# Graph-attention layer on one core: setup loads reordered, edge tables made by GpSimd

## The chip, the cores and the metric

The kernel runs on one core of a Trainium2 chip. The metric is device time in microseconds (us). Engines are named as in the profile: PE (TensorE matmul), PEld (TensorE weight load), DVE (VectorE), ACT (ScalarE), POOL (GpSimd), SP (SyncE, which here only issues DMAs).

## The reference

One graph layer over N = 100,000 nodes with 256 features and E = 25,000 edges sorted by their target `dst`. Every node is normalised and clipped, four weight matrices give queries, keys, values and a skip term, each edge gets a softmax weight among the edges with the same target, and a gate mixes the aggregate with the skip term.

```
h = jnp.maximum(_layernorm(x), 0.0)
q, k, v = h@Wq+bq, h@Wk+bk, h@Wv+bv          # 4 heads of 64
score = einsum('ehd,ehd->eh', q[src], k[dst]) / sqrt(64)
a = exp(score - segment_max(score, dst)[dst]);  sa = a / segment_sum(a, dst)[dst]
rst = segment_sum(v[src] * sa[..., None], dst)
skip = h @ Wskip + bskip
gate = sigmoid(concat([skip, rst, skip - rst]) @ Wg + bg)
rst = gate * skip + (1 - gate) * rst
return x + prelu(_layernorm(rst) * ln_scale + ln_bias)
```

## The kernel before

**Three stages.** The setup loads weights and edge indices and computes derived tables. The node stage goes over 196 blocks of 512 nodes and computes the row that a node without edges has (`rst` is zero there). The edge stage goes over 50 groups (49 of edges, one for targets that straddle partitions), each of 4 edges in each of 128 partitions. It gathers `x[src]` and `x[dst]`, computes attention and scatters the rows of nodes that have edges over the ones that the node stage wrote.

**Order.** Every engine runs its own instruction stream, written by hand; semaphores join them. `steady` emits node steps 0 to 7 as straight code, then a loop, then a straight tail, so a Python integer `k` marks a step outside the loop. In DVE's step `k` come: statistics of block k+3 (`x_stats`, L539), two halves of the scaling of block k (L624), the last combination of block k-3 (L629), `x_bias(k+3)` (L552), and the rows of block k-1 (L640). POOL's step `k` makes reciprocal roots for block k+3 and block k-1 (`rsqrts`, L416: an add and a power), which DVE needs for `x_bias(k+3)` and L640, and from step 4 on it issues a DMA that adds x to the rows. ACT normalises block k+2 (L1059) and squares block k's projections (L1090). PE transposes block k+1 (L1258) and projects block k (L1271).

**Setup of DVE**, in its order: `x_stats` of blocks 0 and 1; a wait for all 19 weight and bias DMAs (`loaded`, NLOAD, L673); node weights `wd_sb` and their bias, split in three bf16 parts (L675 to L668, `setup_done` 1, which PE's first projection waits for); `x_bias` of blocks 0 and 1; `x_stats` of block 2; small constants (L695 to L701); a wait for the edge indices; 27 instructions of edge tables (L708 to L739: equality flags of neighbouring targets `eq_next`, `in_head`, `cont`, and the tables `rows_idx`, `meta`), with `x_bias(2, 2)` among them; the value weights and their bias (L741 to L753, `split_bias` again, `setup_done` 2, needed by the edge stage); the tables `fix_mask` and `fix_same` for targets that straddle partitions, from flags and keys that PE transposes (L1285, L1286). Each of these instructions waits for the one before it (`chain`). Then step 0.

**Setup of SP**, in its order: x blocks 0 and 1, the 19 weight and bias DMAs in one list (L338 to L348), seven DMAs of edge indices into `nat` (L369 to L374; `nat` and its float form `nat_f` lie in the buffer `vs`, under which name the profile shows them), x blocks 2 to 4 (L377), then its steps, each of which loads a block five ahead (L356) and stores a finished one (L364).

## Time and profile before

| | us |
|---|---|
| median of 3 runs (lowest, highest) | 2234.18 (2233.61, 2235.39) |
| the profiled execution, its own time | 2230.95 |
| its span, first to last instruction | 2229.3 |
| start of DVE's node step 0 in it | 51.42 |
| mean granted TensorE clock | 0.979 |

The span is what the trace covers. A row of a timeline gives the start, the duration, the engine, the line, the operation with its output and inputs, how many instructions are merged, and in brackets how long the engine had been idle and what released it. The 40 slices of the page show DVE at 6 tenths in the first slice and 9 in nearly all others of the node stage.

### The profile page before, as it was taken

What the parts mean: (1) busy time and instruction counts of PE and PEld (TensorE: products, weight loads), DVE (VectorE), ACT (ScalarE), POOL (GpSimd) and SP (SyncE); (2) the same over time, 40 slices, a digit from 0 to 9 for tenths busy, and PEclk for the clock granted to TensorE, in tenths of its full rate; (3) what the DMA queues carried; (4) which work ended last, traced back from release to release, by engine and by line L of the source; (5) the groups of instructions that cost most, each with busy time, mean ns of one, the idle gap of its engine ahead of it and who ended that gap; (6) DMA issues with size and microseconds to landing.
All of it is one profiled execution on the core that took longest, in us unless ns stands there. A gap on an engine that the chain in (4) does not pass through costs nothing. (4 is left out here: it accounts for less than half of the span.)

```text
span 2229.3 us, 41016 instructions
## 1 busy us (share of the span) xinstructions
PE 2036.2 (91%) x9837; PEld 1437.4 (64%) x9837; DVE 2079.6 (93%) x6479; ACT 1801.8 (81%) x4784; POOL 1285.4 (58%) x1364
## 2 busy tenths in 40 slices
PE   2999999999999999999996999999999999999980
PEld 1666666666666666666664666666666666666650
DVE  6899999999999999999996699999999999999985
ACT  2999999999999999999996566666766667676662
POOL 1344444444444444444676477777777777777733
PEclk9999999999999999999998999999999999999995
DMA  4599999999999999999998223333333333333320
GB/s 143 122 270 270 270 266 273 269 267 270 273 264 275 267 270 267 278 264 269 292 290 224 85 83 110 108 110 106 110 107 98 107 112 107 107 108 107 104 70 30
DMA packets 124713, 413.59 MB, mean 186 GB/s; under 512 B 22312, under 2 KB 23894, under 8 KB 124610
## 3 DMA queue, kind: packets, MB, share of 16 engines
q0 software_dynamic: 57072, 177.94, 37.8%
q1 hardware_dynamic: 67538, 234.61, 27.6%
q14 instruction: 79, 0.65, 0.1%
q8 instruction: 24, 0.39, 0.1%
HBM read 260.26 MB, written 155.87 MB: 187 GB/s over the span
## 5 line engine op out<-in xcount | busy, mean ns | idle before, releaser
L1271 PE MATMUL y_ps<-wd_sb,hTe 128*128 128x257 f32 x3136 | 788.0, 393 | 0.0
L1271 PEld LDWEIGHTS y_ps<-wd_sb,hTe 128*128 128x128 f32 x3136 | 564.7, 190 | 148.9 <-issue 83.9
L1059 ACT ACTIVATE xn<-xt,xbias,rsqrt 128x256 f32<-128x256 f32 x784 | 404.6, 587 | 26.4 <-DVE xbias L558 25.5
L418 POOL TENSOR_TENSOR rsqrt<-moments,guard 128x8 f32<-128x8 f32 (+1 forms) x200 | 39.4, 197 | 605.6 <-DVE moments L549 598.1
L420 POOL TENSOR_TENSOR rsqrt<-rsqrt,nhalf 128x8 f32<-128x8 f32 (+1 forms) x200 | 327.7, 1639 | 15.7
L1090 ACT ACTIVATE prodT<-y_ps 128x256 f32<-128x256 f32 x784 | 286.2, 370 | 8.0 <-PE y_ps L1271 7.8
L544 DVE BATCH_NORM_STATS2 xstats<-xt 128x6 f32<-128x256 f32 x784 | 273.9, 411 | 7.2 <-DMA xt<-in_x 7.2
L513 POOL DMA_INDIRECT out_rows<-ut,idx_b x200 | 249.4, 1247 | 53.9 <-issue 53.9
L1162 ACT COPY vs<-y_ps 128x528 f32<-128x528 f32 x197 | 117.4, 596 | 191.5 <-PE y_ps L1342 112.5
L624 DVE TENSOR_TENSOR wy<-y_ps,lns_bc 128x514 f32<-128x514 f32 x392 | 247.3, 672 | 8.5 <-ACT prodT L1090 8.4
L476 POOL DMA_INDIRECT xsrc<-in_x,idx_b x200 | 214.5, 1073 | 65.1 <-issue 62.4
L483 POOL DMA_INDIRECT xt<-in_x,idx_b x200 | 216.1, 1080 | 60.6 <-issue 60.6
L1258 PE MATMUL hT_ps<-ident,xn 128*128 128x128 f32 x1568 | 204.8, 274 | 28.0 <-ACT xn L1059 28.0
L1267 PE MATMUL y_ps<-bias,ones 3*128 3x257 bf16 x784 | 152.9, 274 | 83.1 <-DVE wy L624 83.1
L1329 PE MATMUL y_ps<-wv_sb,hTe 128*128 128x264 f32 x788 | 228.1, 412 | 0.0
L1069 ACT ACTIVATE hTe<-hT_ps 128x512 f32<-128x512 f32 x392 | 212.0, 599 | 5.3 <-PE hT_ps L1258 5.3
L1258 PEld LDWEIGHTS hT_ps<-ident,xn 128*128 128x128 f32 x1568 | 184.7, 142 | 48.3 <-issue 27.9
L1332 PE MATMUL y_ps<-wskip_sb,hTe 128*128 128x257 f32 x788 | 203.3, 380 | 0.0
L1315 PE MATMUL qk_ps<-hTe,wq_sb 128*128 128x512 f32 x392 | 188.9, 604 | 0.0
L1315 PE MATMUL qk_ps<-hTe,wk_sb 128*128 128x512 f32 x392 | 184.2, 592 | 0.0
L1329 PEld LDWEIGHTS y_ps<-wv_sb,hTe 128*128 128x128 f32 x788 | 133.4, 189 | 55.7 <-issue 42.9
L1267 PEld LDWEIGHTS y_ps<-bias,ones 3*128 3x128 bf16 x784 | 42.7, 92 | 194.7 <-DVE wy L624 128.4
(185 smaller groups left out, 3932.2 us busy)
## 6 DMA issues: line engine op xcount, KB each, us to landing
xt<-in_x SPq DMA_DIRECT2D x196, 512.0 KB, 6.8
ut<-in_x POOLq DMA_DIRECT2D x100, 512.0 KB, 7.1
out_rows<-ut SPq DMA_DIRECT2D x100, 512.0 KB, 5.8
vs<-in_x POOLq DMA_DIRECT2D x96, 512.0 KB, 7.1
out_rows<-vs SPq DMA_DIRECT2D x96, 512.0 KB, 5.7
states<-acc SPq DMA_DIRECT2D x49, 536.0 KB, 3.4
xsrc<-in_x,idx_b POOLq DMA_INDIRECT x200, 3.1
xt<-in_x,idx_b POOLq DMA_INDIRECT x200, 2.9
```

The costliest lines, as they stand in the source:

```text
L420: nc.gpsimd.tensor_tensor(rsqrt2[:, b, lo:hi], rsqrt2[:, b, lo:hi], nhalf[:, lo:hi], ALU.pow).then_inc(rsqrt_ready, 1)
L476: nc.gpsimd.indirect_dma_start(out=xsrc[:, j % XR, r * F:(r + 1) * F], out_offset=None, in_=x[:, :], in_offset=bass.IndirectOffsetOnAxis(a ...
L483: nc.gpsimd.indirect_dma_start(out=xt[:, (j + FIRST_SLOT) % XS, r * F:(r + 1) * F], out_offset=None, in_=x[:, :], in_offset=bass.IndirectO ...
L513: nc.gpsimd.indirect_dma_start(out=out[:, :], out_offset=bass.IndirectOffsetOnAxis(ap=idx_b[:, (j - 4) % EU, 2 * R + r:2 * R + r + 1], axi ...
L544: last = nc.vector.bn_stats(xstats[:, b, r, :], xt[:, j % XS, r * F:(r + 1) * F])
L624: nc.vector.tensor_tensor(wy[:, j % 2, sl, :], y_ps[:, sl, 0:F + 1], lns_bc[:, None, :].to_broadcast([P, 2, F + 1]), ALU.mult).then_inc(ys ...
L1059: last = nc.scalar.activation(xn[:, b, r * F:(r + 1) * F], xt[:, j % XS, r * F:(r + 1) * F], ACT.Identity, bias=xbias[:, b, r:r + 1], scal ...
L1090: nc.scalar.activation(sq_scr[:, r, :], y_ps[:, r, 0:F], ACT.Square, scale=F ** -0.5, accum_out=moments[:, j % 2, R + r, 1:2]).then_inc(ys ...
L1258: last = nc.tensor.transpose(hT_ps[:, half, q * P:(q + 1) * P], xn[:, b, c * P:(c + 1) * P], ident[:, :])
L1271: last = nc.tensor.matmul(y_ps[:, r, 0:F + 1], hT[:, b, (C * r + c) * P:(C * r + c + 1) * P], wd_sb[:, c, :], start=False, stop=(c == C - 1))
L1315: last = nc.tensor.matmul(qk_ps[:, side, :], weights[:, c, m * P:(m + 1) * P], hTe[:, j % 2, 2 * side + c, :], start=(c == 0), stop=(c == ...
L1329: nc.tensor.matmul(vs_ps[:, r % 2, 0, 0:HV], hTe[:, j % 2, c, r * P:(r + 1) * P], wv_sb[:, c, :, :].rearrange("p h v -> p (h v)"), start=F ...
```

## The change

- **SP** loads in another order: x blocks 0 and 1; what the node weights need (`loaded`, now 6 DMAs); x blocks 2 to 4; what the value weights and the node rows need (`late_loaded`, 5 DMAs); what only the edge stage needs (`edge_loaded`, 8 DMAs). The edge-index DMAs leave SP.
- **POOL** issues the seven edge-index DMAs, after its roots for blocks 0 and 1, and makes the edge tables with its own instructions: parts 0 and 1 around the roots of block 2, parts 2 to 6 at the end of node steps 1 to 5. Equality is computed with a subtract and a `max`/`add` pair (keys are sorted). The cross-partition flags and keys go through two small DRAM tensors (two stores in part 2, two broadcast loads in part 3) in place of PE transposes.
- **DVE** keeps the weights alone. `x_bias` of blocks 0 and 1 comes before the wait for `loaded`, the value weights come right behind `x_stats(2, 2)`, and `x_bias(2, 2)` and the constants behind them. Three small instructions for `fix_idx` move to the point between node stage and edge stage.
- **PE** loses three transposes and the wait for DVE's flags. PE, ACT and DVE wait for `edge_loaded` at the start of the edge stage; ACT's first `edge_copy` waits for `head_indexed`.

```diff
 # SP
+for c in range(C): wskip_sb[:, c] <- w_skip                       # loaded
 gate_rows <- w_gate                                               # loaded
-for c: wskip_sb, wq_sb, wk_sb, wv_sb;  bskip, bv, lns, lnb, alpha, bgate;  bq_col, bk_col   # loaded
+bskip_bc, bgate_bc, lns_bc                                        # loaded
+for k in range(2, AHEAD):
+    sp.dma_start(xt[:, k, :], block_rows(x, k)).then_inc(x_loaded[k], 16)
+wv_sb x2, bv_bc, lnb_bc, alpha_bc                                 # late_loaded
+wq_sb x2, wk_sb x2, bq_col x2, bk_col x2                          # edge_loaded
-sp.wait_ge(table_step, 1);  7 DMAs nat <- src, dst                # edges_loaded
-for k in range(2, AHEAD): xt[:, k] <- x
 # POOL, in step(k, j)
+                if isinstance(k, int) and 1 <= k <= 5:
+                    edge_tables(k + 1)
 # POOL, before its steps
-            for k in range(3):
+            for k in range(2):
                 pool.wait_ge(xmv_ready, k + 1)
                 rsqrts(k, k % 2, 0, R)
+            7 DMAs nat <- src, dst                                # edges_loaded
+            edge_tables(0)
+            pool.wait_ge(xmv_ready, 3)
+            pool.wait_ge(xn_ready, 1)
+            rsqrts(2, 0, 0, R)
+            edge_tables(1)
             steady(pool, step, 0, BLOCKS + 4, MAIN - 2)
 # POOL, new
+            def same_key(out, lower, upper):
+                chain(nc.gpsimd.tensor_tensor(out, lower, upper, ALU.subtract))
+                chain(nc.gpsimd.tensor_scalar(out, out, -1.0, 1.0, ALU.max, ALU.add))
+            def edge_tables(part):
+                if part == 0: 5 memsets; wait edges_loaded; nat_f; in_head; fix_cont
+                if part == 1: eq_next; cont
+                if part == 2: end_keys, end_flags -> DRAM (2 DMAs); row = eq_next + in_head
+                if part == 3: wait ends_stored; fix_seq, key_row <- DRAM (2 DMAs); row = row * SKIP_ROW + key
+                if part == 4: rows_idx (3 wide, 1 narrow); fix_keys (3 narrow)
+                if part == 5: 2 narrow; meta, one per head (4 wide); meta (1 wide)
+                if part == 6: wait ends_loaded; fix_mask; fix_same x2 -> table_ready
 # DVE
             x_stats(0, 0)
             x_stats(1, 1)
+            x_bias(0, 0)
+            x_bias(1, 1)
             dve.wait_ge(loaded, 16 * NLOAD)
 ...
             split_bias(WB['d'], BW)
-            x_bias(0, 0)
-            x_bias(1, 1)
             x_stats(2, 2)
-            constants; wait edges_loaded; edge tables with x_bias(2, 2) inside
+            dve.wait_ge(late_loaded, 16 * NLATE)
             value weights; split_bias(0, WB['d'])
-            fix_mask, fix_same
+            x_bias(2, 2)
+            constants
             steady(dve, step, 0, BLOCKS + 3)
+            dve.wait_ge(table_ready, 1);  reduce_sum, tensor_copy, tensor_tensor -> fix_idx, head_indexed
 # PE
-            pe.wait_ge(table_step, 2);  3 transposes -> table_ps_ready
```

**DVE between the node weights and the value weights.** Before, from the last instruction of the node weights (`bias`) on; `xbias` is the bias of the normalised block, `vs` the edge keys:

```order
L668 SCALAR_TENSOR_TENSOR bias<-ut,ident,wy 3x257
L558 SCALAR_TENSOR_TENSOR xbias<-moments,rsqrt 128x4 x2
L544 BN_STATS xstats<-xt 128x6 x4
L547 MEMSET wait_mark 128x1
L549 BN_AGGR moments<-xstats 128x2 x4
L695 TENSOR_SCALAR negalpha_bc<-alpha_bc 128x1
L696 TENSOR_SCALAR onemalpha_bc<-alpha_bc 128x1
```

Now, at the same place:

```order
L751 SCALAR_TENSOR_TENSOR bias<-ut,ident,wy 3x257
L627 BN_STATS xstats<-xt 128x6 x4
L630 MEMSET wait_mark 128x1
L632 BN_AGGR moments<-xstats 128x2 x4
L780 COPY wskip_sb<-wd_sb 128x1
L781 TENSOR_TENSOR setup_scr<-wv_sb,g_bc 128x256
```

The value weights (L780 on) follow the statistics of block 2 at once; constants and tables are gone from between them.

**DVE ahead of node step 0** (which begins with the statistics of block 3). Before:

```order
L668 SCALAR_TENSOR_TENSOR bias<-ut,ident,wy 3x528
L757 MEMSET fix_mask 4x257
L759 TENSOR_SCALAR fix_mask<-qk_ps 4x128 x2
L762 TENSOR_SCALAR fix_same<-qk_ps,vs 128x128
L763 TENSOR_SCALAR fix_same<-qk_ps,vs,fix_keys 128x128
L544 BN_STATS xstats<-xt 128x6 x4
```

Now:

```order
L751 SCALAR_TENSOR_TENSOR bias<-ut,ident,wy 3x528
L641 SCALAR_TENSOR_TENSOR xbias<-moments,rsqrt 128x4
L796 TENSOR_SCALAR negalpha_bc<-alpha_bc 128x1
L797 TENSOR_SCALAR onemalpha_bc<-alpha_bc 128x1
L798 MEMSET wv_sb 128x8
L799 MEMSET acc 128x268
L800 MEMSET seg_max 128x20
L802 TENSOR_REDUCE head_sel<-ident 128x1 x2
L627 BN_STATS xstats<-xt 128x6 x4
```

The bias of block 2 and the constants stand where the `fix` tables stood.

**POOL in node step 4**, from the roots to the roots of the next step. Before:

```order
L418 TENSOR_TENSOR rsqrt<-moments,guard 128x8
L420 TENSOR_TENSOR rsqrt<-rsqrt,nhalf 128x8
L438 DMA ut<-in_x 128x1024
L418 TENSOR_TENSOR rsqrt<-moments,guard 128x8
L420 TENSOR_TENSOR rsqrt<-rsqrt,nhalf 128x8
```

Now:

```order
L423 TENSOR_TENSOR rsqrt<-moments,guard 128x8
L425 TENSOR_TENSOR rsqrt<-rsqrt,nhalf 128x8
L443 DMA ut<-in_x 128x1024
L549 CAST rows_idx<-fix_keys 128x1
L550 TENSOR_SCALAR fix_keys<-vs 128x1
L552 TENSOR_SCALAR meta<-vs 128x49x4 x4
L553 COPY meta<-vs 128x49x4
L423 TENSOR_TENSOR rsqrt<-moments,guard 128x8
```

Part 5 of the tables (two narrow and five wide instructions) lies behind the DMA and ahead of the next roots.

## Rows read from the trace of the kernel before

**Rows 1.** Windows table: window, length, busy PE, PEld, DVE, ACT, POOL, PEclk, DMA, GB/s

```profile
300.00:600.00 300.00, 280.01 (x1437) 206.91 (x1438) 296.80 (x872) 296.95 (x872) 140.55 (x156) 1.00 0.99 269
```

**Rows 2.** Timeline of DVE in the setup, up to its node step 0

```profile
16.72 0.06 DVE L675 MEMSET lns_bc<- 128x1 f32 x1 [8.95 <-DMA bk_col<-in_L_gnn_bk]
...
25.15 0.48 DVE L668 SCALAR_TENSOR_TENSOR bias<-ut,ident,wy 3x257 bf16<-3x257 bf16 x1
...
28.73 1.41 DVE L544 BATCH_NORM_STATS2 xstats<-xt 128x6 f32<-128x256 f32 x4 [2.96 <-DMA xt<-in_x]
...
30.47 0.12 DVE L695 TENSOR_SCALAR negalpha_bc<-alpha_bc 128x1 f32<-128x1 f32 x1
...
32.01 0.27 DVE L708 CAST vs<-vs 128x198 f32<-128x198 int32 x1
32.31 0.36 DVE L709 TENSOR_TENSOR vs<-vs 128x196 f32<-128x196 f32 x1
...
40.12 0.15 DVE L741 COPY wskip_sb<-wd_sb 128x1 f32<-128x1 f32 x1
...
49.65 0.27 DVE L757 MEMSET fix_mask<- 4x257 f32 x1
...
51.42 1.41 DVE L544 BATCH_NORM_STATS2 xstats<-xt 128x6 f32<-128x256 f32 x4
```

**Rows 3.** Timeline of SP in the setup: start and time of the issue

```profile
3.69 0.66 SPq L342 DMA_DIRECT2D wv_sb<-in_L_gnn_Wv  x1
...
9.60 0.43 SPq L345 DMA_DIRECT2D bgate_bc<-in_L_gnn_bg  x1
```

**Rows 4.** DMA issues: KB each, median us to landing (first two from one-issue windows)

```profile
wv_sb<-in_L_gnn_Wv SPq DMA_DIRECT2D x1, 128.0 KB, 5.6
...
bgate_bc<-in_L_gnn_bg SPq DMA_DIRECT2D x1, 0.5 KB, 5.5
...
ut<-in_x POOLq DMA_DIRECT2D x100, 512.0 KB, 7.1
...
xt<-in_x,idx_b POOLq DMA_INDIRECT x200, 2.9
```

**Rows 5.** Timeline of POOL: root of block 1, then the roots in node steps 2 to 6

```profile
8.13 1.01 POOL L420 TENSOR_TENSOR rsqrt<-rsqrt,nhalf 128x4 f32<-128x4 f32 x1
...
65.65 0.20 POOL L418 TENSOR_TENSOR rsqrt<-moments,guard 128x8 f32<-128x8 f32 x1 [7.12 <-DVE moments L549]
...
71.17 0.20 POOL L418 TENSOR_TENSOR rsqrt<-moments,guard 128x8 f32<-128x8 f32 x1 [3.60 <-ACT xn L1059]
...
77.97 0.20 POOL L418 TENSOR_TENSOR rsqrt<-moments,guard 128x8 f32<-128x8 f32 x1 [4.89 <-DVE moments L549]
78.25 1.64 POOL L420 TENSOR_TENSOR rsqrt<-rsqrt,nhalf 128x8 f32<-128x8 f32 x1
...
83.74 0.19 POOL L418 TENSOR_TENSOR rsqrt<-moments,guard 128x8 f32<-128x8 f32 x1 [2.79 <-DVE moments L549]
...
89.50 0.19 POOL L418 TENSOR_TENSOR rsqrt<-moments,guard 128x8 f32<-128x8 f32 x1 [2.93 <-DVE moments L549]
```

**Rows 6.** Groups of POOL by form: busy us, mean ns of one

```profile
L483 POOL DMA_INDIRECT xt<-in_x,idx_b x200 | 216.1, 1080 | 60.6 <-issue 60.6
...
L408 POOL TENSOR_SCALAR_AFFINE_SELECT ident<-ident 128x128 f32<-128x128 f32 x1 | 0.3, 292 | 0.2 <-POOL fix_idx L406 0.2
```

**Rows 7.** Windows table for PE alone: window, length, PE busy, PEclk, DMA share, GB/s

```profile
50.00:53.80 3.80, 0.00 (x0) 0.50 0.00 0
```

**Rows 8.** Timeline of PE: projections of block 1, first and second half

```profile
54.41 3.80 PE L1271 MATMUL y_ps<-wd_sb,hTe 128*128 128x257 f32 x8
...
58.58 2.00 PE L1271 MATMUL y_ps<-wd_sb,hTe 128*128 128x257 f32 x8
```

**Rows 9.** Timeline of DVE: step 4 of the node stage, first edge group

```profile
78.99 1.27 DVE L629 SCALAR_TENSOR_TENSOR ut<-neg,onemalpha_bc,ut 128x1024 f32<-128x1024 f32 x1
...
1215.69 0.75 DVE L774 SCALAR_TENSOR_TENSOR prodT<-qk_ps,bq_col,kT 128x512 f32<-128x512 f32 x1 [4.87 <-ACT kT L1151]
```

More of the change, by code:

```diff
@@ L230, in gnn_layer @@
         row_ready = sem("row_ready")
-        NLOAD = 7 + 6 * C
+        NLOAD = 4 + C
+        late_loaded = sem("late_weights_loaded")
+        NLATE = 3 + C
+        edge_loaded = sem("edge_weights_loaded")
+        NEDGE = 4 * C
+        rows_made = sem("bias_rows_made")
+        split_step = sem("split_step")
         e_stats_ready = sem("e_stats_ready")
@@ L496, in e_step @@
                 if e_fix(i, -1):
+                    pool.wait_ge(head_indexed, 1)
                     for b in range(2):
@@ L1147, in edge_keys @@
                 n = 2 * g + m
+                if not e_past(g, -1) and m == 0:
+                    act.wait_ge(edge_loaded, 16 * NEDGE)
                 act.wait_ge(e_qk_ps_ready, n + 1)
@@ L1153, in edge_copy @@
             def edge_copy(g, j, r):
+                if not e_past(g, -1) and r == 0:
+                    act.wait_ge(head_indexed, 1)
                 if isinstance(g, int) and g == 2 and r == 0:
```

171 lines of the change are left out of this document (94 added, 77 removed).

## The prediction, made before the changed kernel ran

> **What bounds the kernel now.** I read the windows table first, for what paces the node stage: in a stretch of 300 us DVE and ACT are both busy for 99%, POOL for 47% [rows 1]. DMA's busy share is as high there, but DVE's statistics hardly wait for x blocks after the setup, so the pace is set by DVE and ACT, and a later or earlier first step moves the whole node stage as a block, and the edge stage behind it. Then I read DVE's timeline of the setup [rows 2], because there nothing is in steady state: DVE's step 0 starts at 51.42 us, and up to then DVE is the engine that everyone waits for. So the question is how much sooner DVE can start step 0, and whether POOL, which gets the removed work, becomes late.
>
> **DVE's setup, before, cut into pieces** [rows 2]. A wait for the weights until 16.72; node weights until 25.63 (25.15 + 0.48), that is 8.9 us; the two block biases, until about 25.8; a wait of 2.96 us for x block 2, until 28.73; its statistics, 1.74 us until 30.47; constants, 1.5 us until 32.01; edge tables, 8.1 us until 40.12; value weights, 9.5 us until 49.65; `fix` tables, 1.8 us until 51.42.
>
> **The wait for the weights.** It ended with the last of 19 DMAs. Now it needs x blocks 0 and 1 (1024 KB) and 896 KB of weights: 1920 KB up to `lns_bc`. Before, the DMA at the same place in bytes was the first `wv_sb` (1024 + 384 + four times 128 = 1920 KB): issued at 3.69, landed 5.6 us later, at 9.3 [rows 3, 4]. The one-word broadcast `bgate_bc` took 5.5 us from its issue at 9.60 [rows 3, 4]; it is now the seventh DMA behind x, issued near 4, and so lands near 9.6. I take 9.9. Bounds: 9.3, and 11 if the issues fall behind by 1.2 us. Saved: 16.72 - 9.9 = 6.8 us. The two block biases lie in this wait now (the root of block 1 is done at 9.14 [rows 5]), which saves 0.2.
>
> **The wait for x block 2** (2.96 us) came from the edge DMAs that stood ahead of it on SP. It now ends at 2432 KB in SP's order. At the node stage's 269 GB/s [rows 1], 263 KB per us, the 512 KB behind the 1920 land near 11.2, and DVE asks for it at 9.9 + 8.9 = 18.8. All of the 2.96 us goes. `late_loaded` is complete at 3968 KB: 9.3 + 2048/263 = 17.1. It is asked for at 20.5: hidden, with 3.4 us to spare for the one-word `alpha_bc` and for the edge indices that POOL loads beside it.
>
> **Tables.** The edge tables leave DVE but for `x_bias(2, 2)` (0.1 of it): 8.0 us. The `fix` tables: 1.8 us. Three of the 27 table instructions reappear between the stages, under 1 us at the tables' mean of 0.3 us each; DVE waits 4.87 us for ACT in the first edge group [rows 9], so they are hidden, and so is ACT's new wait for them. PE's three transposes cost nothing on the path.
>
> **Sum for the start of step 0**: 6.8 + 0.2 + 2.96 + 8.0 + 1.8 = 19.7 us. Read forwards: 9.9 + 8.9 + 1.74 + 9.5 + 0.1 + 1.5 = 31.7 for the start of step 0, against 51.42.
>
> **POOL ahead of step 0.** Its new work must leave the roots of block 2 ready when DVE reaches `x_bias(2, 2)`, at 30.1. From 9.14 on: seven DMA issues at 1.1 us each (the mean of an indirect gather, the nearest row with a similar count of rows [rows 6]) until 16.8; five memsets of some 1.6 us in the shadow of the landing; landing of the last between 2.9 us (a gather) and 7.1 us (512 KB) after its issue [rows 4], so 20 to 24, I take 21.5. Then six instructions. No row shows a POOL instruction that reads 196 elements per partition. The nearest is the select over 128, 0.29 us [rows 6]; DVE's own instruction at that width takes 0.36 [rows 2], and I bound POOL at twice that, 0.72. I take 0.5 for a wide one and 0.2 for a narrow one [rows 5], with 0.08 between them because each waits for the last. That makes 3 x 0.58 + 3 x 0.28 = 2.6, until 24.1, and the roots (0.2 + 1.0) until 25.4. Spare: 4.7 us. Part 1 (2.6 us) is done near 28, before the first step's roots. I cost this at nothing; if the landing comes 5 us later the excess is on DVE's path one to one. The DMA issues stand only before POOL's own table work and the roots of block 2; nothing else is queued behind them.
>
> **POOL in steps 1 to 5.** The idle times before the roots are 7.12, 3.60, 4.89, 2.79 and 2.93 us [rows 5]; these are what parts 2 to 6 may use. Part 2: two DMA issues and one wide, 2.2 + 0.6 = 2.8. Part 3: 2.2 + 2 x 0.58 = 3.4. Part 4: 3 x 0.58 + 4 x 0.28 = 2.9. Part 5: 5 x 0.58 + 2 x 0.28 = 3.5, that is 0.7 too long. Part 6: 3 x 0.58 = 1.7. Only part 5 makes DVE wait: 0.7 us, with bounds 0 (wide at 0.29: 2.4 us) and 1.8 (wide at 0.72: 4.6 us). The wait for the DRAM round trip in part 3 begins a step after the stores, and that in part 6 three steps after the loads: nothing.
>
> **The Trainium skill on such work.** "GPSIMD Engine Reference", 3.1, gives an elementwise add of 2048 numbers 4497 ns on GpSimd against 2293 on VectorE, about twice. By that alone a wide two-input instruction would be near my upper bound, and the loss 1.8 instead of 0.7 us. No row of this trace shows that width on POOL.
>
> **TensorE's clock.** Ahead of block 1's projections PE had idled for 11 us, the granted clock was 0.50 (1.2 GHz) [rows 7], and the first eight matmuls took 3.80 us instead of 2.00 at the full clock [rows 8]. Now the transposes of block 2 come right ahead of these projections, not long before them, so the clock may rise sooner. ACT is the other limit there: it now has the normalisation, the squares and the clipping of neighbouring blocks back to back. Gain between 0 and 1.5 us; I take 0.7.
>
> **Total**: 19.7 - 0.7 + 0.7 = 19.7 us. The profiled execution took 2230.95, so it would take 2211.3; the median of 2234.18 lies 3.2 us above it, which I keep: 2214.5.
>
> **Rival A, the order in which transfers land.** Edge indices compete with SP's loads, or `loaded` comes at 11: POOL's roots for block 2 or DVE's first weights are late by 1 to 8 us. Against it: 4.7 us of spare, and the queue empties near 24. For it: the edge DMAs cover 127 partitions with short rows, and on SP their issues took so long that x block 2 was 3 us late [rows 2]. Price: gain 12 to 17, time 2217 to 2222.
>
> **Rival B, DVE slows down while POOL computes.** Wide POOL instructions in steps 1 to 5 sum to 14 x 0.5 = 7 us; if DVE stood still for the part of them that meets its two-input instructions, I price it at half, 3.5 us: 2218. What the trace shows: DVE's combination over 1024 elements, at 78.99, runs inside POOL's power of 1.64 us from 78.25, and takes 1.27 us [rows 5, 9]. Had it waited for the power's end at 79.89, it would have ended 0.9 us later. This speaks against the rival, but those POOL operands are eight elements wide.
> "SBUF — State Buffer", in its section on the two separate sides, says that DVE instructions with two SBUF inputs and GpSimd instructions that read SBUF hold one port pair as an exclusive lock for the whole instruction. By that rule this rival would be the forecast; the trace so far does not agree with it.
>
> **Rival C, slower than before.** POOL's cost per element is steep: its power takes 1.64 us for eight elements against 1.01 for four [rows 5], 0.16 us per element. If the table instructions ran on such a path, they would be the setup's bound. There are 21 wide ones. Their cover is 4.7 + 0.5 x 21 = 15 us and the spare of the steps (4.3 + 0.2 + 2.0 + 1.2 = 8), about 23 in all; with the 19.7 gained, the kernel is slower once 21 wide ones exceed 43 us, that is above 2.0 us each. At 3 us each: 20 us slower, 2254. Against it: the add of eight elements takes the same 0.2 us as that of four, and the select of 128 takes 0.29.
>
> **Rival D, no change.** The node stage is paced by DMA after all (0.99 busy [rows 1]) and takes the gain back. Against it: no waits of DVE for x there. Time 2230 to 2238.
>
> **Chances.** Forecast (gain 17.5 to 22) 0.66; A 0.14; B 0.10; more gain than 22 0.03; C 0.03; D 0.04. What a measurement of this kernel can tell from no change is about 0.2%, 4.5 us. Faster by more than that: 0.93, within it: 0.04, slower: 0.03. The forecast's own range is 2212 to 2217; with A and B it reaches 2220, and it ends at 2211.5 below (`loaded` at 9.3, no loss in part 5, the clock gain in full).
>
> **What would show it.** In the changed trace: DVE's step 0 at 31.7 (each us later is a us of time); its first weight instruction at 9.9, released by a DMA of `lns_bc` or `bgate_bc`; no idle time before the statistics of block 2 nor before `wskip_sb`; no idle time before `x_bias(2, 2)`, or A is right; POOL's wide instructions at 0.3 to 0.7 us; DVE waiting for POOL's roots in step 5 only, by under 2 us; L640's and L629's successors in steps 1 to 5 as long as before (0.48 and 1.27), or B is right. Wrong would be a DVE wait on roots in several steps, or a node stage that takes longer per step than before.

## Result, and the profile after

The changed kernel took 2218.61 us (median of 6, 2217.73 to 2221.36) beside 2234.33 us of the kernel before (median of 6, 2232.78 to 2235.39): ratio 0.9931, 95% interval 0.9918 to 0.9944, a gain of 15.7 us. The forecast was 2214.5 us, within 2211.5 to 2220. The gain is real, and 4 us smaller than forecast: it lies inside the wide range, and below the 17.5 to 22 us that the forecast gave for itself without a rival. In two later sessions the ratio was 0.9947 (0.9933 to 0.9960) and 0.9941 (0.9927 to 0.9955); a part of this kernel's executions takes 2221 to 2224 us with a mean granted clock of 0.979 or 0.980, the others 2217.7 to 2219.4 with 0.981, and the median moves with their mix. The profiled execution took 2217.73 us, its span is 2216.0.

VectorE's timeline of the setup, after (start, time, engine, line, operation; what it waited for in brackets). It answers to [rows 2] and, for the root of block 1, to [rows 5]:

```profile
9.06 0.16 DVE L641 SCALAR_TENSOR_TENSOR xbias<-moments,rsqrt 128x4 f32<-128x4 f32 x1 [1.36 <-POOL rsqrt L425]
10.23 0.06 DVE L760 MEMSET lns_bc<- 128x1 f32 x1 [1.01 <-DMA lns_bc<-in_L_gnn_ln_scale]
...
11.89 0.35 DVE L766 TENSOR_SCALAR wd_sb<-wskip_sb,wmean 128x256 f32<-128x256 f32 x1
...
13.38 0.65 DVE L766 TENSOR_SCALAR wd_sb<-wskip_sb,wmean 128x256 f32<-128x256 f32 x1
...
19.50 1.39 DVE L627 BATCH_NORM_STATS2 xstats<-xt 128x6 f32<-128x256 f32 x4
...
21.22 0.12 DVE L780 COPY wskip_sb<-wd_sb 128x1 f32<-128x1 f32 x1
...
24.81 0.50 DVE L792 COPY pos<-bv_bc 3x256 f32<-3x256 f32 x1
...
30.99 0.14 DVE L641 SCALAR_TENSOR_TENSOR xbias<-moments,rsqrt 128x4 f32<-128x4 f32 x1
...
32.62 1.41 DVE L627 BATCH_NORM_STATS2 xstats<-xt 128x6 f32<-128x256 f32 x4
```

The wait for weights ends at 10.23 instead of 16.72, nothing waits before the statistics of block 2 (19.50) nor behind them, and step 0 starts at 32.62 instead of 51.42: 18.80 us gained. Three instructions are longer than elsewhere: the second L766 took 0.65 us for the first one's 0.35, L792 0.50 for 0.28 (L753 in the kernel before), and L751, at 18.95, 0.62 for 0.48 (L668 before). GpSimd's timeline of the same stretch, the roots of node step 2, and node steps 4 and 5:

```profile
8.97 0.77 POOL L564 DMA_DIRECT2D vs<-in_src  x1
...
12.86 1.02 POOL L516 MEMSET meta<- 128x1050 f32 x1
...
18.29 0.35 POOL L522 CAST vs<-vs 128x198 f32<-128x198 int32 x1 [3.53 <-DMA vs<-in_dst]
18.72 0.57 POOL L504 TENSOR_TENSOR vs<-vs 128x196 f32<-128x196 f32 x1
19.39 0.94 POOL L505 TENSOR_SCALAR vs<-vs 128x196 f32<-128x196 f32 x1
...
21.93 1.05 POOL L425 TENSOR_TENSOR rsqrt<-rsqrt,nhalf 128x4 f32<-128x4 f32 x1
...
24.66 0.51 POOL L504 TENSOR_TENSOR vs<-vs 128x196 f32<-128x196 f32 x1
...
46.32 0.20 POOL L423 TENSOR_TENSOR rsqrt<-moments,guard 128x8 f32<-128x8 f32 x1 [4.65 <-DVE moments L632]
...
61.18 0.52 POOL L549 CAST rows_idx<-fix_keys 128x1 int32<-128x1 f32 x1
61.79 0.32 POOL L550 TENSOR_SCALAR fix_keys<-vs 128x1 f32<-128x1 f32 x1
62.20 3.99 POOL L552 TENSOR_SCALAR meta<-vs 128x196 f32<-128x196 f32 x4
66.25 0.72 POOL L553 COPY meta<-vs 128x196 f32<-128x196 f32 x1
67.06 0.20 POOL L423 TENSOR_TENSOR rsqrt<-moments,guard 128x8 f32<-128x8 f32 x1
```

The memset of `meta` lies over L766's second instruction (13.38), and a `TENSOR_TENSOR` of GpSimd (24.66) over L792; over L751 lies the one at 18.72. The roots of block 2 were done at 22.98, 8.0 us before VectorE asked for them. Part 5 of the tables (61.18 to 66.97) held the roots of step 5 back, and this is where VectorE waits. Its timeline in steps 2 and 5:

```profile
48.30 0.16 DVE L641 SCALAR_TENSOR_TENSOR xbias<-moments,rsqrt 128x4 f32<-128x4 f32 x1 [0.51 <-POOL rsqrt L425]
...
69.05 0.16 DVE L641 SCALAR_TENSOR_TENSOR xbias<-moments,rsqrt 128x4 f32<-128x4 f32 x1 [2.31 <-POOL rsqrt L425]
69.13 1.81 DVE L723 SCALAR_TENSOR_TENSOR vs<-wy,rsqrt,lnb_bc 128x256 f32<-128x256 f32 x4
```

TensorE's timeline at block 1 (to [rows 8]), where the first eight matmuls took 2.81 us instead of 3.80, and the windows table of the steady stretch (to [rows 1]), where VectorE and ScalarE are busy for 99% as before:

```profile
35.73 2.81 PE L1321 MATMUL y_ps<-wd_sb,hTe 128*128 128x257 f32 x8
...
38.80 2.00 PE L1321 MATMUL y_ps<-wd_sb,hTe 128*128 128x257 f32 x8
```

```profile
300.00:600.00 300.00, 279.44 (x1439) 206.35 (x1437) 296.57 (x875) 296.87 (x876) 138.38 (x154) 1.00 1.00 268
```

For the rest one measure is used: when VectorE starts the statistics of a node step (L544 before, L627 after). This table is worked out from those starts in every trace. "Turn" is the mean of 8 steps between blocks 16 and 168, "last" the start of the last node block's statistics, "to end" from there to the end of the trace. The column "0 to 7 without 1 to 2" is the one that shows GpSimd's tables; in the last three rows it also holds a longer step 0. The sessions ran on different chips, and no run was made to tell a chip's share in a difference from an execution's.

```
kernel          step 0   1 to 2  0 to 7 without 1 to 2  step 7   turn    last     to end
before          51.42    9.03    32.90                  93.35    46.71   1172.26  1057.0
before_again    52.06    9.85    32.91                  94.82    46.83   1175.97  1058.0
before_third    51.80    8.98    32.91                  93.69    46.85   1175.35  1057.3
after           32.62    7.95    36.04                  76.61    46.87   1158.59  1057.4
after_again     33.20    7.90    36.05                  77.15    46.86   1158.95  1057.8
after_third     32.70    8.13    36.07                  76.90    46.87   1158.98  1058.0
order_only      41.80    6.91    32.90                  81.61    46.92   1165.03  1056.4
tables_only     41.82    8.12    36.08                  86.02    46.87   1168.08  1058.0
spread          33.05    8.93    33.71                  75.69    46.86   1157.71  1057.7
fine            32.55    8.80    34.24                  75.59    46.85   1158.40  1058.4
warm_pe         34.35    7.18    35.70                  77.23    46.87   1159.22  1058.1
values_late     23.27    6.98    38.14                  68.39    46.86   1152.28  1067.0
values_late2    23.14    6.99    37.53                  67.66    46.77   1149.78  1060.6
best            22.98    7.11    35.70                  65.79    46.75   1147.70  1060.6
```

The expectations below count one step too many at one place: where they say "step 8", the column "step 7" is meant.

### The profile page after: what moved, and what is told of

Read it like the earlier page. It is cut to its first block and busy times, and to the rows that moved or that the text cites. A ratio compares the mean times of both kernels' runs of the same rounds, so it can differ in the third digit from the quotient of the medians.

```text
span 2216.0 us, 41027 instructions
## 1 busy us (share of the span) xinstructions
PE 2036.0 (92%) x9834; PEld 1437.3 (65%) x9834; DVE 2075.4 (94%) x6452; ACT 1806.2 (82%) x4784; POOL 1314.2 (59%) x1410
## 5 line engine op out<-in xcount | busy, mean ns | idle before, releaser
L1105 ACT ACTIVATE xn<-xt,xbias,rsqrt 128x256 f32<-128x256 f32 x784 | 404.6, 587 | 20.5 <-DVE xbias L641 19.2
L425 POOL TENSOR_TENSOR rsqrt<-rsqrt,nhalf 128x8 f32<-128x8 f32 (+1 forms) x200 | 328.8, 1644 | 15.7
L627 DVE BATCH_NORM_STATS2 xstats<-xt 128x6 f32<-128x256 f32 x784 | 274.0, 411 | 4.2 <-DMA xt<-in_x 4.1
L723 DVE SCALAR_TENSOR_TENSOR ut<-wy,rsqrt,lnb_bc 128x256 f32<-128x256 f32 x400 | 167.4, 480 | 1.4
```

The costliest lines, as they stand in the source:

```text
L425: nc.gpsimd.tensor_tensor(rsqrt2[:, b, lo:hi], rsqrt2[:, b, lo:hi], nhalf[:, lo:hi], ALU.pow).then_inc(rsqrt_ready, 1)
L627: last = nc.vector.bn_stats(xstats[:, b, r, :], xt[:, j % XS, r * F:(r + 1) * F])
L1105: last = nc.scalar.activation(xn[:, b, r * F:(r + 1) * F], xt[:, j % XS, r * F:(r + 1) * F], ACT.Identity, bias=xbias[:, b, r:r + 1], scal ...
```

## Experiments

**Do both halves add up?** Two kernels, each with one half of the change. The first is the kernel before with the new order on SP and the new waits; the tables stay on VectorE, behind the value weights:

```diff
+ for k in range(2, AHEAD):                 # on SP, ahead of wv_sb, wq_sb, wk_sb
+     sp.dma_start(xt[:, k, :], block_rows(x, k))
+ dve.wait_ge(late_loaded, 16 * NLATE)      # behind the statistics of block 2
  sp.dma_start(nat[...], src / dst)         # edge indices stay on SP, now last
```

> The kernel before with the new order of the weights' loads and the new waits (gate and skip weights first, x blocks 2 to 4 behind them, then value weights, then the edge stage's weights), but with the edge indices loaded and all edge tables made as before, by VectorE, after the value weights. Theory (the two parts of the change add up: the loads' order gives the wait at 10 us, 6.9, and x block 2's wait, 3.0; the tables give 9.8): node step 0 starts 9.0 to 9.9 us earlier than in the kernel before, at 41.5 to 42.4 us, and the time is 9 us below it, about 2225 (2224 to 2226.5). Rival (VectorE would again wait, for the edge indices or for the value weights, because SP's list ahead of them has become no shorter): step 0 later than 43 us and a gain under 8 us. Rival of the other kind (part of what the tables gave was really taken from the loads): a gain over 11 us.

Measured: 2224.70 us (2223.09 to 2226.52) beside 2233.84; ratio 0.9962 (0.9949 to 0.9976). Step 0 at 41.80, that is 9.62 us earlier, as expected, and the time 9.1 us lower. The wait for the weights ended at 10.34, and nothing waited for x block 2. The node steps behind it are those of the kernel before to the hundredth (32.90), but for one: from step 1 to 2 it takes 6.91 us, not 9.03. More on that below.

The second is the changed kernel with SP's old list:

```diff
- wskip, w_gate, three rows | x blocks 2 to 4 | wv, three rows | wq, wk, bq, bk
+ all weights in the old order, one count (NLOAD = 19) | x blocks 2 to 4
```

> The changed kernel with SP's list of weights as in the kernel before (all weights first, one count for all of them), and x blocks 2 to 4 right behind it; edge indices and tables stay with GpSimd. Theory (VectorE's setup is a chain, and each part of the change takes out what it held): the wait for the weights at 10 us is back (6.9 us), the 9.8 us of table work and the 2.96 us wait for x block 2 stay away; node step 0 at 38.9 us (38.3 to 39.8), from there to step 8 as in the changed kernel, 43.9 us with the 2.3 us wait for the roots, and the time about 10.5 us below the kernel before (9.5 to 11.5), 3 to 5 us above the changed kernel. Rival (GpSimd's DMAs for the edge indices, or its table operations, are what holds VectorE's setup once the loads are late): step 0 after 40.5 us.

Measured: 2227.44 us (median of 10) beside 2233.76; ratio 0.9975 (0.9965 to 0.9984), 6.3 us and not the 9.5 to 11.5 expected. Step 0 came at 41.82, not 38.9, and this is above the 40.5 that the rival named. VectorE's timeline shows where the 3 us went:

```profile
19.48 0.06 DVE L756 MEMSET lns_bc<- 128x1 f32 x1 [10.15 <-DMA bk_col<-in_L_gnn_bk]
...
28.69 1.39 DVE L623 BATCH_NORM_STATS2 xstats<-xt 128x6 f32<-128x256 f32 x4
```

The wait for x block 2 is gone, but the wait for the weights ends 2.8 us later than in the kernel before. The DMA issues of the two kernels, for the last of the weights (KB each, median us from issue to landing), before first:

```profile
bk_col<-in_L_gnn_bk SPq DMA_DIRECT2D x2, 0.5 KB, 5.1
```

```profile
bk_col<-in_L_gnn_bk SPq DMA_DIRECT2D x2, 0.5 KB, 7.2
```

The two 0.5 KB columns are issued at nearly the same time (11.34 against 11.02) and land 7.2 instead of 5.1 us later, with 1.5 MB of x blocks and GpSimd's edge indices now under way beside them. No run separates these two, so the rival, which named the edge indices, is not refuted. The wait for x block 2 is gone in both halves: in the first at no cost, since the new order puts that block behind the weights that are wanted first and the others behind it; in the second against 2.76 us of a longer wait for the weights. So it is in part by chance that the starts add up, 9.62 + 9.60 = 19.2 for the 18.8 of both together: the 2.96 us count twice there, and the 2.76 us are taken off. Nor did all of the second half's start reach the end. By step 7 it was 7.3 us (93.35 - 86.02), after the waits for GpSimd's roots.

**Part 5.** The last two parts spread over four steps:

```diff
- if isinstance(k, int) and 1 <= k <= 5:
+ if isinstance(k, int) and 1 <= k <= 7:
      edge_tables(k + 1)
- part 5: two narrow, four meta heads, copy;  part 6: the fix tables
+ part 5: two narrow, head 0;  6: heads 1, 2;  7: head 3, copy;  8: the fix tables
```

> The changed kernel with the last two parts of GpSimd's table work spread over four node steps (4 to 7) in place of two: two narrow operations and meta head 0, then heads 1 and 2, then head 3 and the copy, then the fix tables. Everything else is as in the changed kernel. Theory (part 5, four two-operation tensor_scalar of 1.0 us each and a copy of 0.7, is longer than the time before the roots are wanted, and costs 2.7 us in step 5): no step after step 3 waits for the roots by more than the kernel before does, starts at step 6 fall from 70.9 to about 68.1 us, and the time is 2.7 us below the changed kernel's (about 2216, from 2.0 to 3.0 lower). Rival (the 2.7 us are a stall that the next steps would have had anyway, since the transfers set the pace there): step 6 starts earlier and the gain is gone by step 20; the time is that of the changed kernel within 1 us. A third way: with the work in more steps, each of the steps 5 to 7 waits a few tenths, and the gain is about half, 1.3 us.

Measured: 2217.21 us (2217.11 to 2218.86) beside 2221.56 of the changed kernel in the same session; ratio to before 0.9930 (0.9916 to 0.9943). The medians flatter it, since the changed kernel had three of its long executions there; the spans of the two traces are 1.4 us apart (2215.4, 2216.8). In the traces the tables' cost falls from 3.14 us (36.04 - 32.90) to 0.81, by 2.3 us, and no step behind step 2 waits for the roots any more: VectorE's step 5 takes 6.02 us instead of 8.48. But the steps 5 and 6, over which its two heads and the next part lie, take 6.02 and 5.84 us for 5.75 and 5.76 in the kernel before, though GpSimd stood idle for 1.0 us between those heads and the roots:

```profile
68.71 2.07 POOL L549 TENSOR_SCALAR meta<-vs 128x196 f32<-128x196 f32 x2
71.79 0.20 POOL L423 TENSOR_TENSOR rsqrt<-moments,guard 128x8 f32<-128x8 f32 x1 [1.01 <-DVE moments L638]
```

About 1 us of the gain was lost at another place, from step 1 to 2 (8.93 instead of 7.95), where this kernel differs in nothing. The first eight matmuls of block 1 took 3.80 us there, as in the kernel before, and not 2.81. Hence the next experiment.

**TensorE ahead of the first steps.** Only this is added to the changed kernel:

```diff
  step(0, 0)
+ for n in range(38):
+     nc.tensor.transpose(qk_ps[:, 0, ...], ident[:, :], ident[:, :])
  steady(pe, step, 1, BLOCKS)
```

> The changed kernel with 38 extra transposes of the identity into a free PSUM bank, issued by TensorE behind its setup step, in the 6 us (27.1 to 33.3) in which it stood idle ahead of the first node steps. Nothing reads them. Theory (the interval of VectorE's steps 1 to 2 was 9.0 and 9.9 us in the two traces of the kernel before, 7.9 in both of the changed kernel, 6.9 with the order of loads alone, and that is the slower matmuls behind TensorE's idle time): the granted clock is 1.00 from 30 us on, the first eight matmuls of L1321 there take 2.0 us instead of 2.8, the interval is 6.9 us, and step 8 comes 1.0 us earlier. Rival (the interval is set by something else, such as ScalarE's first operations, and the slow matmuls lie beside it): the matmuls are fast and the interval stays at 7.9 within 0.2.

TensorE's timeline in this kernel:

```profile
29.91 4.31 PE L1336 MATMUL qk_ps<-ident 128*128 128x128 f32 x38
35.03 1.09 PE L1308 MATMUL hT_ps<-ident,xn 128*128 128x128 f32 x8 [0.81 <-ACT xn L1105]
...
37.12 2.00 PE L1321 MATMUL y_ps<-wd_sb,hTe 128*128 128x257 f32 x8
```

The matmuls take 2.00 us instead of 2.81, and the interval 7.18 instead of 7.95; from step 0 to 7 it is 42.88 us against 43.99. So the theory holds for the interval, for 1.1 us up to step 7, if less fully than expected (6.9). The time does not show it: 2223.35 us (2218.98 to 2225.18), with the changed kernel not timed beside it. The profiled execution is the quickest of the five. The other four, 2222.6 to 2225.2 us at a granted clock of 0.979 or 0.980, are not explained by its trace. In it step 0 came 1.7 us later than in the changed kernel's first trace. The weights landed 1.15 us later:

```profile
11.38 0.06 DVE L760 MEMSET lns_bc<- 128x1 f32 x1 [2.15 <-DMA lns_bc<-in_L_gnn_ln_scale]
```

In three traces of the changed kernel that wait ended at 10.23, 10.92 and 10.52. Another 0.6 us are longer VectorE instructions. The longest of them is the first L766, which now fell under GpSimd's memset:

```profile
12.87 1.02 POOL L516 MEMSET meta<- 128x1050 f32 x1
...
13.03 1.01 DVE L766 TENSOR_SCALAR wd_sb<-wskip_sb,wmean 128x256 f32<-128x256 f32 x1
```

L766 ended 0.15 us after the memset's end here (14.04 and 13.89), in the changed kernel's first trace (14.03 and 13.88) and in its third (14.12 and 13.97), though it had started at 13.03, 13.38 and 13.72. In the second trace it started after the memset and took 0.35 us. A `TENSOR_REDUCE` over the same 256 elements under the memset took its usual 0.42 us (12.74 in the first trace). So this `TENSOR_SCALAR` is not slowed by a share, it is held until the memset is over.

The theory also fits the 6.91 us of the kernel with the order alone: there TensorE worked on the tables' transposes and on block 0 right up to step 1. It doesn't say why the spread kernel, the same up to there, had 3.80 us where the changed kernel had 2.81; that stays open.

**Smaller pieces.** The memsets go into GpSimd's idle time at 2.5 us, one small piece into each of the steps 1 to 7, and the rest into steps 168 to 171:

```diff
- if isinstance(k, int) and 1 <= k <= 5: edge_tables(k + 1)
+ TABLE_STEPS = {1: "ends", 2: "row", 3: "rows", 4: "tiles0", 5: "tiles1", 6: "head0", 7: "head1",
+                BLOCKS - 28: "keys", BLOCKS - 27: "heads", BLOCKS - 26: "flags", BLOCKS - 25: "same"}
```

> The changed kernel with GpSimd's table work cut finer: its memsets of meta, masks and index rows right after its first constants (it stands idle from 2.5 to 6 us), then one small piece in each of the node steps 1 to 7, and the rest (narrow keys, the four meta heads, flags, fix tables) in the steps 168 to 171, ahead of the first gathers of step 174. Theory 1 (the meta memset at 12.9 us slowed VectorE's work beside it: L766's second instruction took 0.65 us for the first one's 0.35): L766 takes 0.35 both times and step 0 starts 0.3 us earlier, 32.3 against 32.6. Theory 2 (GpSimd has about 3 us free in each step and only longer pieces cost): from step 3 on no interval is over 0.15 us longer than in the kernel before (5.52, 6.81, 5.76, 5.75, 5.76, 5.76), step 8 comes at 73.5 us or earlier instead of 76.6 and 77.2, and the time is 3 to 4 us below the changed kernel's, 2215 to 2218. Rival: the pieces cost wherever they stand, each step with one is 0.2 to 0.6 us longer, those at 168 to 171 too, and the time is that of the spread over four steps (2217) or above.

Theory 1 held: step 0 started 22.10 us after the end of the wait for the weights (10.45 to 32.55), and 22.39 us in the changed kernel (10.23 to 32.62). VectorE's timeline, both instructions of the line that is L766 in the changed kernel:

```profile
12.11 0.35 DVE L783 TENSOR_SCALAR wd_sb<-wskip_sb,wmean 128x256 f32<-128x256 f32 x1
...
13.61 0.36 DVE L783 TENSOR_SCALAR wd_sb<-wskip_sb,wmean 128x256 f32<-128x256 f32 x1
```

Theory 2 fell: 2219.80 us (2218.54 to 2221.12; ratio 0.9938, 0.9924 to 0.9951), which is no better than the changed kernel's three ratios, and step 7 at 75.59 and not 73.5. The steps with a piece took 5.95, 6.82, 5.95, 6.28, 5.84 and 5.84 us for 5.52, 6.81, 5.76, 5.75, 5.76 and 5.76 in the kernel before, 1.3 us in all, and the steps 169 to 171 another 1.0. No wait for GpSimd stands in these steps. What does stand there is longer instructions on both engines. VectorE, then GpSimd, in this kernel:

```profile
55.66 1.94 DVE L740 SCALAR_TENSOR_TENSOR ut<-wy,rsqrt,lnb_bc 128x256 f32<-128x256 f32 x4
...
61.61 0.34 DVE L658 SCALAR_TENSOR_TENSOR xbias<-moments,rsqrt 128x4 f32<-128x4 f32 x1
...
67.96 1.86 DVE L740 SCALAR_TENSOR_TENSOR vs<-wy,rsqrt,lnb_bc 128x256 f32<-128x256 f32 x4
```

```profile
54.62 1.46 POOL L542 TENSOR_SCALAR vs<-vs 128x196 f32<-128x196 f32 x1
56.17 0.74 POOL L543 TENSOR_TENSOR vs<-vs 128x196 f32<-128x196 f32 x1
...
62.00 1.74 POOL L545 COPY rows_idx<-vs 128x196 int32<-128x196 int32 x1
```

And VectorE where GpSimd does no table work, in the kernel with the order alone:

```profile
62.69 0.15 DVE L566 SCALAR_TENSOR_TENSOR xbias<-moments,rsqrt 128x4 f32<-128x4 f32 x1
62.76 1.67 DVE L648 SCALAR_TENSOR_TENSOR ut<-wy,rsqrt,lnb_bc 128x256 f32<-128x256 f32 x4
```

Four combinations took 1.94 and 1.86 us instead of 1.67, a block's bias 0.34 instead of 0.15; GpSimd's copy took 1.74 us where the same copy took 1.00 in the changed kernel, and its multiplication 1.46 instead of 0.74. Each holds up the other while they overlap, by 0.1 to 0.7 us at a time. This is rival B, at some tenths of a us per step. Whether it is a lock on a port, as "SBUF — State Buffer" of the Trainium skill, section "SBUF: two separate sides", says, the rows of the node steps don't decide; the direction agrees. The three rows of L766 under the memset do fit a hold to the end of the instruction.

**VectorE's value weights at the change of stages.** The remaining 9.8 us of edge-stage weights in the setup, moved to where VectorE waited 3.2 us for ScalarE and then 4.2 and 7.5 us:

```diff
- value_columns(); value_bias()             # 26 operations behind the statistics of block 2
+ if isinstance(k, int) and k == BLOCKS + 2: value_columns()     # ahead of dve.wait_ge(neg_ready)
+ value_bias()                              # behind steady(dve, ...), scratch in wv, acc, prodT
```

> As the finer cut, and VectorE's work for the value and skip weights of the edge stage (26 operations, 9.8 us in the setup of the changed kernel) moved to where that engine stands idle at the change of stages: the columns' part ahead of its last node operation, which waited 3.2 us there, the bias rows behind it, ahead of waits of 4.2 and 7.5 us. GpSimd's first table part moves into step 1. Theory (VectorE's order of work sets the start of the node steps, and its idle time at the change of stages is free): step 0 at 23 us instead of 32.6, the steps from there as in the kernel before within 1.5 us, the change of stages at most 1.5 us longer; the time 2206 to 2210, 9 us below the finer cut. Rival 1 (TensorE and ScalarE can't follow: TensorE is busy until 27 us with its own setup step): the first wait of VectorE in step 0 takes 2 to 4 us and the gain is 5 to 7. Rival 2 (the change of stages is a chain through VectorE): all of the 9 us come back there, and the time is 2215 or more.

Measured: 2219.34 us (2218.07 to 2221.22). Step 0 came at 23.27 as expected. From there to step 7 it took 45.1 us, 3.2 more than in the kernel before (41.9) and not within 1.5; step 7 was still 7.2 us ahead of the finer cut; from the last block to the end it took 1067.0 us for 1058.4. So the outcome is rival 2's, but TensorE's timeline names another cause than a chain through VectorE:

```profile
1196.31 3.50 PE L1378 MATMUL hT_ps<-ident,xn 128*128 128x128 f32 x16 [27.00 <-DVE bias L768]
```

The first edge transposes need no bias. They stood behind the wait for it, written once ahead of the whole stage. That wait moved:

```diff
- pe.wait_ge(setup_done, 2)                 # ahead of the edge stage
+ if r == 0 and not e_past(g, -1):
+     pe.wait_ge(setup_done, 2)             # ahead of the first matmul with bias3, wv_sb
```

> As the run with VectorE's value and skip weights moved to the change of stages, with one wait of TensorE moved: there TensorE waited for these weights ahead of its first edge transposes (it stood idle from 1169 to 1196 us, until VectorE's last bias row), and now it waits ahead of the first matmul that reads them. Theory (that wait alone gave the 9 us back): TensorE's first edge transposes start about 1185 us, behind ScalarE's normalised rows, and from VectorE's last node block to the end of the span it takes 1057.5 to 1059.5 us, not 1067.0; the time is 7 to 9 us below the first form, 2211 to 2213.5. Rival (the change of stages is a chain through VectorE whatever waits for what): 1064 us or more from the last node block to the end, the time 2217 or more.

Measured: 2212.63 us (2210.18 to 2213.72, 4 runs) beside 2235.14; ratio 0.9901 (0.9886 to 0.9916). TensorE now:

```profile
1182.91 1.94 PE L1377 MATMUL hT_ps<-ident,xn 128*128 128x128 f32 x8 [16.11 <-ACT xn L1208]
...
1193.83 0.39 PE L1403 MATMUL y_ps<-bias,ones 3*128 3x264 bf16 x2 [0.67 <-DVE bias L768]
```

From the last block to the end: 1060.6 us, above the 1057.5 to 1059.5 expected and below the rival's 1064. 6.4 of the 8.6 us that were lost there came back through one line. 2.6 to 3.2 us more than in the changed kernel's three traces (1057.4 to 1058.0) remain, more than the 1.5 I allowed for, and what they are is not shown.

**The best version found** adds 32 transposes behind TensorE's first ones:

```diff
  transposes(0, 0)
+ for n in range(32):
+     nc.tensor.transpose(qk_ps[:, 0, ...], ident[:, :], ident[:, :])
  pe.wait_ge(setup_done, 1)
```

> As the run before it, with 32 extra transposes of the identity into a free PSUM bank between TensorE's first transposes and its wait for the node weights, where it stood idle from 11.8 to 19.9 us (they are read by nothing). Theory (with step 0 at 23 us the slow matmuls behind that idle time, 3.4 us for the first eight of L1349 against 2.0 later, are what VectorE waits for in steps 0 and 1: 1.5 + 1.6 + 1.6 + 0.6 us): these eight take 2.0 us, the interval from step 0 to 1 falls from 6.3 to 4 us or less, step 8 comes 2 to 3 us earlier, and the time is 2 to 3 us below the run before. Rival (they delay TensorE's setup step, since they run slowly themselves at 0.25 us each, 8.0 us in all): no gain, or up to 1 us lost.

```profile
11.76 5.40 PE L1361 MATMUL qk_ps<-ident 128*128 128x128 f32 x32
19.58 1.09 PE L1336 MATMUL hT_ps<-ident,xn 128*128 128x128 f32 x8 [2.42 <-DVE bias L768]
...
20.92 2.00 PE L1349 MATMUL y_ps<-wd_sb,hTe 128*128 128x257 f32 x8
```

Measured: 2211.23 us (2210.30 to 2212.59, 4 runs), ratio to before 0.9899 (0.9883 to 0.9914). It is 7.7 us below the changed kernel in the same session (2218.97), and 23.9 below the kernel before. The matmuls took 2.00 us instead of 2.75, the interval from step 0 to 1 fell from 5.64 to 4.17 (4 or less was expected), and step 7 came 1.9 us earlier, a little less than the 2 to 3 expected. The times of the two last kernels differ by 1.4 us, which their ranges don't separate.

**Both kernels again, unchanged**, for what differs from execution to execution.

> The kernel before, unchanged, for a second trace of it. In the first pair of traces VectorE's node steps 16 to 170 took 46.71 us for a turn of 8 in the kernel before and 46.87 us in the changed kernel: 3.0 us over the whole node stage, though the change touches nothing there. Theory T (executions differ so by themselves): this trace shows a turn anywhere between 46.7 and 46.9 us, and the differences between two traces of one kernel are as large as those between the kernels. Rival U (the change slows the steady steps, by where something lies in memory or how the transfers are phased): this trace shows 46.71 us again, within 0.03, and the changed kernel's second trace 46.87 us, within 0.03.

> The changed kernel, unchanged, for a second trace and five more rounds of times. Both theories: node step 0 starts at 32.6 us (within 0.2) and VectorE's statistics wait 2.3 us (within 0.3) for GpSimd's roots at 69 us, behind the four meta heads. T: a turn of 8 steady steps somewhere in 46.7 to 46.9 us, ratio to the kernel before 0.9925 to 0.9932 (16.7 us gained by step 7, less the 1 us of small operations between the stages). U: 46.87 us within 0.03, and the ratio 0.994 (13.4 us).

> The changed kernel once more, beside the two above and for the spread of its executions: 17 of its times so far lie between 2217.7 and 2223.3. Theory (its executions differ by when the first loads land and by stretches of the lower clock, not by the change): step 0 between 32.6 and 34.4 us with the difference already in the wait for the weights at 10 us, the intervals of the steps 0 to 8 as in the two traces before within 0.1 us, 44.0 us in all, a turn of 8 steady steps 46.86 us within 0.03, and the times again from 2217.5 to 2224. Rival: a turn outside of 46.83 to 46.89.

> The kernel before once more, for a third trace of it. So far a turn of 8 steady steps took 46.71 and 46.83 us in its two traces and 46.87, 46.86 and 46.87 us in three of the changed kernel. Theory V (the pace is one of the execution, drawn anew each time within about 46.7 to 46.9 us): this turn lies above 46.85 or near 46.7 again, that is, anywhere in the range. Rival W (each kernel has a pace of its own, and that of the kernel before is 46.83 with one odd execution): 46.83 within 0.02, 0.04 us a turn or 1 us in all below the changed kernel's, which would be about the 1.0 us that is still missing between the starts of step 7 (16.7 us apart) and the medians (15.7 us apart). Both: the interval from step 0 to step 3 is 17.8 to 18.7 us, and the span 2229 to 2235.

Measured: 2235.71 and 2234.33 us before; 2221.56 (2218.47 to 2223.26) and 2218.97 (2218.67 to 2223.83) after. Up to step 7 the traces of one kernel agree in all but two places: the landing of the weights (step 0 within 0.6 us; 33.20 was outside of the 32.6 expected) and the interval from step 1 to 2 before (8.98 to 9.85). The steady turn was 46.71, 46.83 and 46.85 us in the kernel before and 46.87, 46.86 and 46.87 in the changed one. So most of the 3 us that the first pair of traces showed over the node stage was one quick trace of the kernel before, the very one on which the prediction rests; whether its chip or the execution made it quick is not separated. Theory T holds against U for 2.2 of the 3.0 us, but not for all, and the second session's ratio (0.9947) was the one that U named and not T's, with three of the five executions of the long kind: between V and W the third trace (46.85) doesn't decide. It lies at the edge of what W allows, and the changed kernel's three turns scatter by 0.01 us only, far less than V says. A remainder of 0.01 to 0.04 us a turn stays open (24 turns: 0.2 to 1 us). No group of VectorE or ScalarE in the steady stretch differs by over 1 ns in 480, so it lies between instructions, and the quicker turns of the last two versions (46.77 and 46.75) are not explained either.

## Why the prediction was nearly right, point by point

- **The range.** The measured gain, 15.7 us, lies in the full range, and outside the 17.5 to 22 us to which the prediction gave a chance of 0.66. The part of the range that caught it was there for the rivals A and B. What moved the gain out of its own range was mostly part 5 (2.0 us more than forecast), an excess beyond that step's own bounds, so the full range held in part by luck.
- **Wait for the weights** (9.9, bounds 9.3 to 11): 10.23 in the first trace, 10.92 and 10.52 in the next two. Right within the bounds, 0.3 us late in the first trace. The DMA at the same place in bytes had given 9.3, and all three lie 0.9 to 1.6 above that: what held is the margin, and in the kernel with the added transposes (11.38) the upper bound did not.
- **Node and value weights unchanged** (8.9 and 9.5): 9.27 (10.23 to 19.50) and 9.77 (21.22 to 30.99). The working took VectorE's durations as fixed while GpSimd works beside it. That missed 0.6 us, and the finer cut shows the cause for L766. This is rival B already in the setup.
- **Block 2's wait, `late_loaded`, tables, `fix` tables**: gone as predicted. Step 0 at 32.62 against 31.7: the 0.9 us are the two points above. That the wait for x block 2 also goes with the tables' half alone, but then at the price of a longer wait for the weights, was not in the working; it only shows when the halves are taken apart.
- **GpSimd ahead of step 0** (nothing, 4.7 us spare): nothing, 8.0 spare. DMA issues took 0.50 to 0.77 us, not 1.1, and the edge indices were there at 18.29, not 21.5.
- **Steps 1 to 5** (0.7 us, 0 to 1.8): **the step that failed.** Part 5 took 5.8 us instead of 3.5, and cost 2.7 us. The mechanism, the engine and the step were right; the size was not. A two-operation `TENSOR_SCALAR` over 196 elements took 0.88 to 1.01 us, a one-operation one 0.74 to 0.89, a `TENSOR_TENSOR` 0.50 to 0.62. One "wide" value of 0.5, with VectorE's doubled time as its upper bound, was right for additions only, and part 5 holds four of the slowest kind. By the rule of the Trainium skill's "GPSIMD Engine Reference", section 3.1, twice VectorE's time, the estimate would have been 1.8 us. The traces agree with it in the rough only: the additions took about 1.5 times VectorE's 0.36, `TENSOR_SCALAR` and the int32 copy over 2 times, and a conversion to int32 1.2 times, so no one factor bounds all kinds. The four heads of `meta` are worse still, since VectorE made all four in one instruction (the kernel before):

```profile
39.11 0.57 DVE L737 TENSOR_SCALAR meta<-vs 128x784 f32<-128x784 f32 x1
```

  GpSimd's four took 3.99 us in its place. Step 2 was costed at nothing and took 0.57 us more than before (6.09 for 5.52), of which the next step gave 0.24 back. 0.51 of it is the wait at 48.30 for roots that began at 46.32. The moments that they need were done at 45.79, and GpSimd had been idle for 4.65 us; in the kernel before that lag was 0.08 us. Part 3 begins only at 48.23, so its work did not stand ahead of them. What delayed them is not shown.
- **TensorE's clock** (0.7, 0 to 1.5): +1.0 us (starts 18.80 apart at step 0, 19.78 at step 2). Right for the first pair and in mechanism: the eight matmuls took 2.81 us for 3.80, behind transposes that ran slowly themselves (1.97 us). The size is not stable, though: the interval was 8.98 to 9.85 us in three traces of the kernel before, 7.90 to 8.13 in three of the changed one, and 8.93 in the spread kernel, which is the same up to there. What was not seen is that 1.1 more was to be had, shown by the added transposes.
- **Sum up to step 7**: 19.7 - 0.9 (start of step 0) + 0.3 (clock) - 0.3 (step 2) - 2.0 (part 5) = 16.8, measured 93.35 - 76.61 = 16.74. From there to the medians (15.7) another 1.0 us is lost, of which 0.2 to 1 may be the steady turn; the rest is within what executions of one kernel differ by.
- **The base.** The profiled execution lay 3.2 us below the median, and the prediction kept that distance. Its quicker turn (46.71) has not come back in two further traces of this kernel. Taking the gain off the median was right.
- **Rivals.** A fell: nothing on GpSimd came late. B was underrated in one sense: it is real, as the finer cut shows, with tenths of a us a step, where I had argued from operands eight elements wide that it was not. That the time came out near its 2218 is no proof of it: the largest loss, 2.31 us in step 5, is a plain wait. Its own share is the 0.6 us in the setup and some tenths in steps 3 and 5. C fell: no wide instruction took 2.0 us. D fell: the gain was not taken back.

## What to carry to other kernels

A setup that is one engine's chain paid back most of what was taken out of it (9.1 of 9.6 us with the order alone, 6.3 of 9.6 with the tables alone), but each piece has to be followed to what it then meets: here x block 2 came early at no cost only together with the weights' new order, and the value weights came off the chain only when a wait written once ahead of a whole stage moved to the matmul that reads them. Work handed to an engine with free time is not free: size it by kind of instruction and keep each step's share well inside the time before that engine is wanted, and count some tenths for what it does to its neighbour. When two traces are compared, look first at what an execution does by itself: three traces of one kernel told more than one closer look at a pair.

## What the runs showed of the hardware

- GpSimd at 128x196, f32: `TENSOR_TENSOR` 0.50 to 0.62 us, conversion from int32 0.35, one-operation `TENSOR_SCALAR` 0.74 to 0.89, two-operation 0.88 to 1.01, int32 copy 1.00. The instruction with two tensor inputs was quicker than either `TENSOR_SCALAR`.
- The same instructions took up to 1.74 us beside VectorE's node work, and VectorE's beside them up to 16% longer (1.94 for 1.67); a lone memset of GpSimd turned a 0.35 us `TENSOR_SCALAR` into 0.65 and 1.01, by holding it to 0.15 us after its own end, and left a `TENSOR_REDUCE` at 0.42.
- TensorE after idle time: eight transposes 1.94 us and the first eight matmuls 3.8, later 1.04 and 2.00. This is so even where the profile's granted clock reads 1.00 over that whole stretch, as at 36.96 us in the kernel with the order alone:

```profile
36.96 3.79 PE L1284 MATMUL y_ps<-wd_sb,hTe 128*128 128x257 f32 x8
...
41.00 2.00 PE L1284 MATMUL y_ps<-wd_sb,hTe 128*128 128x257 f32 x8
```

  Go by the matmuls' own time there, not by the clock's column.
- Two loads of 0.5 KB landed 7.2 us after their issue instead of 5.1 with 1.5 MB of x blocks and the edge indices issued close by; which of the two did it was not tried.
